# One VectorE comparison of two tensors, read straight from PSUM, for the type one-hots of a graph kernel

**Trace summary.** One profiled execution on the slowest core, in us unless ns is written; L12 is line 12 of the kernel. 1 busy time (PEld: TensorE's weight loads), 2 busy tenths in 40 slices (PEclk: granted clock), 3 DMA queues, 4 the chain that ended last, 5 costly groups with the idle time before them and its releaser, 6 DMA issues.

```text
span 3900.4 us, 98000 instructions
## 1 busy us (share of the span) xinstructions
PE 2968.7 (76%) x23072; PEld 2517.6 (65%) x23073; DVE 2727.4 (70%) x9017; ACT 1415.8 (36%) x5286; POOL 2689.6 (69%) x2662
## 2 busy tenths in 40 slices
PE   1788888888888577777777777568888888888875
PEld 0677777777777466666666666556666666666654
DVE  7666666666666466666666666588888788887868
ACT  5455555555555344444444444331111111111113
POOL 2577777777777777777777777317777777777750
PEclk9899999999999899999999999889999999999998
DMA  4233333333222444444444444525555555555571
GB/s 115 68 90 89 90 90 90 91 91 91 89 86 87 115 133 133 137 135 133 131 136 133 133 135 133 75 88 159 163 161 167 159 163 163 160 165 162 163 128 66
DMA packets 375745, 477.34 MB, mean 122 GB/s; under 512 B 186608, under 2 KB 248376, under 8 KB 375596
## 3 DMA queue, kind: packets, MB, share of 16 engines
q0 software_dynamic: 98736, 234.36, 24.3%
q1 hardware_dynamic: 213625, 170.03, 15.4%
q10 hardware_dynamic: 63360, 72.68, 5.3%
HBM read 330.99 MB, written 145.80 MB: 122 GB/s over the span
## 4 chain that ended last, share of the span: by engine, by line
issue 23%; POOL 17%; SPq 16%; DVE 13%; DMA 12%; PE 11%; DVEq 4%; ACT 2%; ACTq 0%; POOLq 0%
POOL ring L576 13%; SPq L435 9%; SPq L385 5%; DMA records<-edge_records 5%; DMA ring<-in_x_dram,gather_idx 4%; PE bank L1678 4%; DVE acc L1332 4%; POOL rows_by_source L561 3%; DVE product L1318 3%; DMA ring<-scaled_nodes,gather_idx 2%; DVEq L385 2%; DVE product L1323 1%; ACT ring L736 1%; PE bank L1661 1%; PE bank L1651 1%
## 5 line engine op out<-in xcount | busy, mean ns | idle before, releaser
L595 POOL DMA_INDIRECT ring<-scaled_nodes,gather_idx x880 | 866.4, 985 | 429.1 <-issue 413.5
L576 POOL DMA_INDIRECT ring<-in_x_dram,gather_idx x880 | 909.9, 1034 | 296.4 <-issue 267.8
L561 POOL DMA_INDIRECT rows_by_source<-ring,scatter_idx x880 | 891.9, 1014 | 303.1 <-issue 218.3
L1489 PE MATMUL bank<-rel_parts,acc 125*128 125x258 bf16 x6600 | 835.6, 278 | 3.0 <-ACT product L647 2.9
L1489 PEld LDWEIGHTS bank<-rel_parts,acc 125*128 125x128 bf16 x6600 | 659.3, 100 | 104.7 <-issue 3.4
L1678 PE MATMUL bank<-product,onehot_w 128*128 128x257 f32 x1760 | 496.8, 405 | 171.2 <-DVE product L1318 165.4
L1661 PE MATMUL bank<-rel_parts,ring 125*128 125x257 bf16 x3960 | 521.0, 275 | 9.1 <-DVE ring L1307 0.9
L1478 PE MATMUL bank<-ident,type_col 128*128 128x128 f32 x1100 | 233.1, 310 | 376.3 <-ACT type_col L634 376.3
L1172 DVE TENSOR_TENSOR acc<-acc,bank 128x129 f32 x880 | 255.1, 290 | 346.7 <-PE bank L1550 259.4
L1678 PEld LDWEIGHTS bank<-product,onehot_w 128*128 128x128 f32 x1760 | 298.3, 194 | 280.7 <-issue 148.5
L1661 PEld LDWEIGHTS bank<-rel_parts,ring 125*128 125x128 bf16 x3960 | 381.1, 98 | 109.6 <-DVE ring L1307 28.6
(11 more groups left out here) (221 smaller groups left out, 4566.6 us busy)
## 6 DMA issues: line engine op xcount, KB each, us to landing
ring<-rows_by_source SPq DMA_DIRECT2D x220, 325.0 KB
early_relation_rows<-product ACTq DMA_DIRECT2D x330, 129.0 KB
ring<-early_relation_rows SPq DMA_DIRECT2D x110, 387.0 KB
early_relation_rows<-product ACTq DMA_DIRECT2D x110, 258.0 KB
ring<-early_relation_rows SPq DMA_DIRECT2D x110, 258.0 KB
records<-edge_records SPq DMA_DIRECT2D x880, 2.0 KB
rows_by_source<-ring,scatter_idx POOLq DMA_INDIRECT x880
ring<-in_x_dram,gather_idx POOLq DMA_INDIRECT x880
```

Source lines behind the costliest of these rows:

```text
L561: pool.indirect_dma_start(row_dram, bass.IndirectOffsetOnAxis(ap=scatter_idx[m][:, s:s + 1], axis=0), out_rows[m][:, s * W0:(s + 1) * W0], ...
L576: pool.indirect_dma_start(xg[q][:, s * H:(s + 1) * H], None, x_halves, bass.IndirectOffsetOnAxis(ap=gather_idx[q][:, s:s + 1], axis=0)).th ...
L595: pool.indirect_dma_start(hg[q][:, s * W1:(s + 1) * W1], None, h_dram, bass.IndirectOffsetOnAxis(ap=gather_idx[q][:, s:s + 1], axis=0)).th ...
L1489: mm = pe.matmul(banks[t][:, 0:W1], early_onehot[q][:, c0:c0 + P], rel_part[part][:, k * W1:(k + 1) * W1], start=(part == 0 and k == 0), s ...
```

**Old kernel.**

| | before |
|---|---|
| median of 3 runs | 3904.24 us (3901.56 to 3909.26) |
| profiled execution, its time | 3902.25 us |
| its span | 3900.4 us |
| TensorE (PE) busy | 2968.7 us, 76% |
| VectorE (DVE) busy | 2727.4 us, 70% |
| GpSimd (POOL) busy | 2689.6 us, 69% |
| ScalarE (ACT) busy | 1415.8 us, 36% |

**Task.**

```python
# layer 0: weighted means over edges, both directions
x_fwd = segment_sum(w * x[col, :128], row) / clip(deg_row, 1)
x_bwd = segment_sum(w * x[row, 128:], col) / clip(deg_col, 1)
x = layernorm(x + concat([x_fwd, x_bwd]))
# layer 1: messages with one of 500 relation rows per edge
m = clifford_linear(h[src] * relation_emb[edge_type], msg_w, msg_b)
m = m * sigmoid(relation_emb[edge_type] @ gate_w.T + gate_b) * norm(deg_src[src], deg_dst[dst])
x = layernorm(x + clifford_linear(h + segment_sum(m, dst), upd_w, upd_b))
```

**Change tried.** The four comparisons of a tensor with a scalar become one comparison of two tensors: the spread types in PSUM (float32), repeated for the four chunks, against the names of the chunks, repeated along the edges. The copies of ScalarE, their tiles and semaphores are gone; the names are no longer shifted by 250. TensorE's next spread waits for the comparison that reads the bank, where it waited for ScalarE's copy.

```diff
-            pool.iota(iota_type[:, :], pattern=[[RT, RK]], base=-(R // 2), channel_multiplier=1,
+            pool.iota(iota_type[:, :], pattern=[[RT, RK]], base=0, channel_multiplier=1,
...
-            def copy_early_types(spread, e, num):
-                act.wait_ge(early_spread, e + 2)
-                act.wait_ge(early_onehot_ready, e)
-                act.activation(types_early[:, 0:num * P], spread[:, 0:num * P], ACT.Copy, scale=1.0, bias=-float(R // 2)
-                               ).then_inc(early_copied, 1)
...
-            def copy_types(q, n, peel):
-                act.wait_ge(types_spread, n)
-                if not peel:
-                    act.wait_ge(type_onehot_ready, n - 1)
-                act.activation(types_bf[:, 0:BY_PE[q] * P], type_bank[:, 0:BY_PE[q] * P], ACT.Copy, scale=1.0, bias=-float(R // 2)
-                               ).then_inc(types_copied, 1)
...
-            def early_onehots(q, e, num):
-                dve.wait_ge(early_copied, e + 1)
+            def types_equal(out, spread, num):
+                types = spread_cols(spread, num)[0:RT, :].unsqueeze(1).broadcast_to([RT, RK, num * P])
+                names = iota_type[0:RT, :].unsqueeze(2).broadcast_to([RT, RK, num * P])
+                return dve.tensor_tensor(tiles(out[:, 0:RK * num * P], RK), types, names, ALU.is_equal)
+
+            def early_onehots(spread, q, e, num):
+                dve.wait_ge(early_spread, e + 2)
                 dve.wait_ge(early_rows_done, e)
-                for k in range(RK):
-                    eq = dve.tensor_scalar(early_onehot[q][:, k * num * P:(k + 1) * num * P], types_early[0:RT, 0:num * P],
-                                           iota_type[0:RT, k:k + 1], None, ALU.is_equal)
-                eq.then_inc(early_onehot_ready, 1)
+                types_equal(early_onehot[q], spread, num).then_inc(early_onehot_ready, 1)
...
             def type_onehots(q, n):
-                dve.wait_ge(types_copied, n)
-
-                for k in range(RK):
-                    eq = dve.tensor_scalar(type_onehot[q][:, k * BY_PE[q] * P:(k + 1) * BY_PE[q] * P],
-                                           types_bf[0:RT, 0:BY_PE[q] * P],
-                                           iota_type[0:RT, k:k + 1], None, ALU.is_equal)
-                eq.then_inc(type_onehot_ready, 1)
+                dve.wait_ge(types_spread, n)
+                types_equal(type_onehot[q], type_bank, BY_PE[q]).then_inc(type_onehot_ready, 1)
...
             def spread_early_types(spread, q, e, num):
                 pe.wait_ge(early_col_ready, e)
-                pe.wait_ge(early_copied, e)
+                pe.wait_ge(early_onehot_ready, e + 1)
...
                 pe.wait_ge(type_col_ready, n)
                 if not first:
-                    pe.wait_ge(types_copied, n - 1)
+                    pe.wait_ge(type_onehot_ready, n - 1)
```

More of the change, by code:

```diff
@@ L198, in build_gnn @@
         AT_ONCE = max(IN_FORWARD + IN_BACKWARD)
-        types_early = sb("types_early", [P, AT_ONCE * P], BF16)
         early_onehot = [acc1[0:RT, 8 * EC + q * RK * AT_ONCE * P // 2:8 * EC + (q + 1) * RK * AT_ONCE * P // 2].bitcast(BF16)
@@ L204, in build_gnn @@
         row_bank_forward, row_bank_backward = (bank[6], bank[7]), (bank[6],)
-        types_bf = onehot[0]
         type_bank = bank[SUM_BANKS]
+        assert max(BY_PE + IN_FORWARD + IN_BACKWARD) * P <= 512
         row_bank = [[bank[SUM_BANKS + 1 + BY_PE[0] * q + t] for t in range(BY_PE[q])] for q in range(2)]
@@ L291, in build_gnn @@
         early_spread = sem("early_spread")
-        early_copied = sem("early_copied")
         early_onehot_ready = sem("early_onehot_ready")
@@ L353, in build_gnn @@
         types_spread = sem("types_spread")
-        types_copied = sem("types_copied")
         type_onehot_ready = sem("type_onehot_ready")
@@ L381, in tiles, with spread_cols @@
             return ap.rearrange("p (s c) -> p s c", s=n)
+        def spread_cols(spread, num):
+            return spread[:, 0:num * P]
         def columns(engine, table, first, n, most):
@@ L690, in forward @@
                     copy_turned_onehot(n + 1, 1 - q)
-                    if not peel:
-                        copy_early_types(type_bank_forward, n + 1, IN_FORWARD[1 - q])
                 weigh_rows(k, m, peel)
@@ L704, in _ @@
             act.activation(gate[0:RT, :], gate_z[0:RT, :], ACT.Sigmoid, bias=gate_bb[0:RT, :]).then_inc(gate_ready, 1)
-            act.sem_inc(early_copied, 1)
             act.sem_inc(early_rows_kept, 1)
@@ L708, in _ @@
                 type_column(m // 2, m % 2, m + 1, 0, IN_FORWARD[m % 2])
-                copy_early_types(type_bank_forward, m + 1, IN_FORWARD[m % 2])
                 if m > 1:
@@ L721, in early_backward @@
                 type_column(i, q, i * 2 + (q + 1 + G), IN_FORWARD[q], IN_BACKWARD[q])
-                copy_early_types(type_bank_backward, i * 2 + (q + 1 + G), IN_BACKWARD[q])
             def keep_backward(i, q):
@@ L837, in _ @@
             type_columns(0, 1, True)
-            copy_types(0, 1, True)
             indices1(0, 1, True)
@@ L842, in _ @@
                     type_columns(i, q, False)
-                    copy_types(1 - q, i * 2 + q, False)
                     indices1(i, q, False)
-            copy_types(1, G, False)
             def stage(b, p):
@@ L1083, in forward @@
                     if not peel:
-                        early_onehots(1 - q, n + 1, IN_FORWARD[1 - q])
+                        early_onehots(type_bank_forward, 1 - q, n + 1, IN_FORWARD[1 - q])
             keys(0, 0)
@@ L1141, in _ @@
                                  bias_raw[:, :].rearrange("p (b c) -> p b c", b=B4)))
-            dve.sem_inc(early_onehot_ready, 1)
+            dve.sem_inc(early_onehot_ready, 2)
             for m in range(DEEP + 1):
-                early_onehots(m % 2, m + 1, IN_FORWARD[m % 2])
+                early_onehots(type_bank_forward, m % 2, m + 1, IN_FORWARD[m % 2])
             with dve.Fori(1, ROUNDS - 1) as k:
@@ L1190, in backward @@
                 if following and STORES == 2:
-                    early_onehots(1 - q, n + (G + 1), IN_BACKWARD[1 - q])
+                    early_onehots(type_bank_backward, 1 - q, n + (G + 1), IN_BACKWARD[1 - q])
             dve.sem_inc(acc0_added, 2 * UNROLL)
@@ L1200, in _ @@
             if STORES == 2:
-                early_onehots(0, G + 1, IN_BACKWARD[0])
+                early_onehots(type_bank_backward, 0, G + 1, IN_BACKWARD[0])
             onehots0(0, 0)
@@ L1475, in spread_early_types @@
                 pe.wait_ge(early_col_ready, e)
-                pe.wait_ge(early_copied, e)
+                pe.wait_ge(early_onehot_ready, e + 1)
                 for t in range(num):
-                    mm = pe.matmul(spread[:, t * P:(t + 1) * P], type_col[q][:, t:t + 1].broadcast_to([P, P]), ident[:, :],
+                    mm = pe.matmul(spread_cols(spread, num)[:, t * P:(t + 1) * P], type_col[q][:, t:t + 1].broadcast_to([P, P]), ident[:, :],
                                    start=True, stop=True)
@@ L1482, in early_rows @@
             def early_rows(banks, q, e, num):
-                pe.wait_ge(early_onehot_ready, e + 1)
+                pe.wait_ge(early_onehot_ready, e + 2)
                 pe.wait_ge(early_rows_kept, e)
@@ L1648, in spread_types @@
                 if not first:
-                    pe.wait_ge(types_copied, n - 1)
+                    pe.wait_ge(type_onehot_ready, n - 1)
                 for t in range(BY_PE[q]):
-                    mm = pe.matmul(type_bank[:, t * P:(t + 1) * P], type_col[q][:, t:t + 1].broadcast_to([P, P]),
+                    mm = pe.matmul(spread_cols(type_bank, BY_PE[q])[:, t * P:(t + 1) * P], type_col[q][:, t:t + 1].broadcast_to([P, P]),
                                    ident[:, :], start=True, stop=True)
```

**Estimate beforehand.** GpSimd was taken to bound the final stage, a TensorE-ScalarE loop the backward stage. Some 25 us lost in the final stage, 5 to 15 us gained backward and nothing forward gave 3915 us, from 3865 to 3950.

**After the run.** Slower: a run takes 1.1% more time than it did.

| | before | after |
|---|---|---|
| median of 3 runs | 3904.24 us | 3952.89 us (3952.74 to 3962.62) |
| after / before | | 1.0111 (95% interval 1.0089 to 1.0132) |
| span of the profiled execution | 3900.4 us | 3950.9 us |
| DVE busy | 2727.4 us | 2778.3 us |
| POOL busy | 2689.6 us | 2736.2 us |

What follows compares the result with a forecast made beforehand.

Steps and rivals of the forecast that it cites:

- the loss that the forecast carried to the end: Final stage: a GpSimd gather begun inside the comparison of indices stretches about 0.25 us more per pair, some 25 us.
- The price of the new instruction: VectorE's new type comparison: about 0.69 us for one tile, 1.2 us for two, against 0.74 and 0.93 us for four old.
- All that fits into the 0.79 us of slack: Final stage: VectorE's 0.79 us wait for gathered rows per pair covers its some 0.27 us loss and TensorE's later spread.
- The spread behind the comparison adds "a few tenths": Final stage: TensorE's spread, now after VectorE's comparison, may add a few tenths of a us per pair.
- GpSimd sets the final stage's pace, and a stretched gather carries the loss: Final stage: GpSimd gathers without pause, VectorE close behind; one gather stretches about 0.25 us more per pair, some 25 us.
- The backward loop is left alone, 5 to 15 us gained: Backward stage: TensorE's 1.51 us wait for ScalarE's type column stays; gathers less stretched by old comparisons gain 5 to 15 us.
- The strongest way to the other side: Backward stage: GpSimd sets pace, 220 steps shorten 0.3 us each, about 3860 us; chance of faster by over 0.2%: 0.36.
- Nothing in the forward stage: Forward stage: the change gains nothing there.

**Why the prediction was right in its direction and too small.**

The forecast was 3915 us, slower by 11 us; the kernel took 3952.89 us, slower by 49 us (ratio 1.0111, 1.0089 to 1.0132), just above the top of the range, 3950 us. The main cause is the final stage. There VectorE and TensorE form a chain without slack, and the change lengthens it twice per pair of steps: the two-tile comparison takes 0.28 us more of VectorE's time (0.86 to 1.14 us from its start to that of the next add), and TensorE's next spread, behind that comparison instead of beside it, makes VectorE wait for the sums (0.60 to 0.91 us from the comparison of indices to the next add). Less 0.11 us in which VectorE's loop branch came out shorter, that is the growth of the median pair from 10.33 to 10.81 us. With the same short branch the pair was 10.21 us with the final stage alone put back, 10.49 us with the change and a second bank for the spread types, 10.81 us with the change: 0.28 us for the comparison and 0.32 us for the spread. The whole kernel took 3916.22 us with the final stage put back, beside 3917.24 us for the kernel before (ratio 0.9992, 0.9966 to 1.0017), and the ratio was 1.0020 (1.0003 to 1.0038) with the second bank.

That the direction came out is in part luck: the loss that the forecast carried to the end is not the one that did it, and the two that did it were held to be covered by slack.

- *The price of the new instruction* (0.69 us for one tile, 1.2 us for two, worked out from other comparisons): right. Measured 0.684 and 1.218 us. The Trainium skill, "VectorE: DVE Perf Modes", section "Why PSUM operands drop a tier", says that a float32 operand in PSUM keeps an instruction at the plain rate; the trace agrees, with 0.53 us (1.218 - 0.684) for 512 more elements.
- *"All that fits into the 0.79 us of slack"* (VectorE's idle time that the timeline put down to the gather's DMA): this step failed. None of it was slack. VectorE's queue spent that time on its loop branch, register loads and issue, and the gathered rows had landed 0.61 us before it asked for them, in the median pair of the kernel before. With the change 0.66 us of the same idle time are still there; the rest is the branch, 0.19 us in place of 0.31 us.
- *The spread behind the comparison adds "a few tenths"*: right in kind and size (0.31 us), but wrongly put into the slack.
- *GpSimd sets the final stage's pace, and a stretched gather carries the loss*: this failed too. The stretch came as forecast (1.05 to 1.35 us), and GpSimd's queue runs nearly without a pause, but VectorE does not wait for it: with the change, rows landed 1.03 us before VectorE asked (median). With the second bank one gather was still stretched to 1.33 us, the other was back from 1.29 to 0.96 us, and the pair fell by 0.32 us. The stretches follow the pace.
- *The backward loop is left alone, 5 to 15 us gained*: wrong. The loop through ScalarE's type column and TensorE was rightly named as the pace, but its step grew from 5.38 to 5.48 us, 220 times; by the counts of gathers the stage lost 18 us. The diff's two waits need two different register values where the old ones shared one, and so the wait for the type column came to stand on a register instruction ahead of the matmul. With both waits at one value it is on the matmul again, the step is 5.38 us and the ratio 1.0046 (1.0028 to 1.0065). The gathers there did not get shorter without the old comparisons either: 1035 ns on average before, 1048 ns with the change, 1029 ns with both waits at one value.
- *The strongest way to the other side* (GpSimd sets the backward pace, and freed of the old comparisons its steps shorten by 0.3 us): fell. With the old comparisons gone and the late wait back on the matmul, the step is 5.38 us, exactly that of before.
- *Nothing in the forward stage*: it gained 12 us by the counts of its scatters (mean 1015 to 1001 ns). That VectorE's operations now fall at better moments for GpSimd is argued, not shown.

**What to carry to other kernels.**

Before idle time is counted as slack, ask what the engine would have waited for next: the name on a wait is only the last of several, the chain of waits shows the queue's own work under it, and the moment at which the data landed tells whether anybody waited for it. An engine whose queue is nearly always full need not set the pace. When a hop through another engine is taken out, look at who was freed by it: ScalarE's quick copy had released the PSUM bank early, and its loss put TensorE's next work behind the slow reader; a second bank gave that back. On a loop without slack, look at which instruction carries the wait that ends last. Here letting two waits share a value put it back on the matmul.

**What the runs showed of the hardware that was not expected.**

- On TensorE a late wait that stood on an instruction ahead of the matmul cost 0.08 to 0.10 us per step: from the start of ScalarE's copy to the spread 0.24 us (medians) where the matmul itself had that wait, 0.32 us where a register instruction had it, 0.34 us where a semaphore instruction had it. A register instruction between two waits cost nothing where it ran before the late wait ended. The stretch from the next matmuls to those behind them grew too, from 0.95 to 0.98 us with the change, and was back at 0.95 us with both waits at one value; why is open.
- The Trainium skill, "SBUF — State Buffer", section "SBUF: two separate sides", says that a VectorE instruction with two inputs in SBUF and a GpSimd instruction that reads SBUF lock each other out of a shared port until the first is done. The trace agrees in kind: the gather that began 0.16 us after L1281, with 0.52 us of it left, took 1.35 us where its neighbours took 0.95 us. In the final stage of the changed kernel and of the kernel before, a gather that began inside such an instruction was stretched by the time left of it less 0.12 us, in the median. A stretched instruction is a symptom, though, and need not be on the path.
- The same loop's branch on VectorE took 0.31 us to the next register instruction in the kernel before and 0.19 us in the six others, in nearly every pair. Why is open.
